# Last turn of a two-layer graph network: the second half of the rows in two quarters of 128 columns

**Trace summary.** One profiled execution on the slowest core, in us unless ns is written; L12 is line 12 of the kernel. 1 busy time (PEld: TensorE's weight loads), 2 busy tenths in 40 slices (PEclk: granted clock), 3 DMA queues, 4 the chain that ended last, 5 costly groups with the idle time before them and its releaser, 6 DMA issues. The chain is left out here.

```text
span 1091.4 us, 25406 instructions
## 1 busy us (share of the span) xinstructions
PE 1079.9 (99%) x10102; PEld 907.3 (83%) x10102; DVE 706.7 (65%) x1318; ACT 542.1 (50%) x980; POOL 290.2 (27%) x277
## 2 busy tenths in 40 slices
PE   9999999999999999999999999999999999999997
PEld 6888788888888888788888888888888888888887
DVE  7785766666676575765756666575765757666544
ACT  5663553625446373563735446363562735546352
POOL 1542231232322223322232322223322222322200
PEclk9999999999999999999999999999999999999999
DMA  7000100100010000100100010000100001010000
GB/s 263 2 24 20 41 24 21 41 20 19 22 40 22 20 19 22 40 22 20 40 13 28 22 40 22 20 19 22 40 22 20 22 18 40 22 35 9 1 20 20
DMA packets 26861, 32.60 MB, mean 30 GB/s; under 512 B 4432, under 2 KB 23376, under 8 KB 26448
## 3 DMA queue, kind: packets, MB, share of 16 engines
q1 hardware_dynamic: 26400, 31.93, 8.8%
q10 hardware_dynamic: 432, 0.26, 0.1%
HBM read 23.80 MB, written 8.39 MB: 29 GB/s over the span
## 5 line engine op out<-in xcount | busy, mean ns | idle before, releaser
L953 ACT ACTIVATE cat_hi<-bank 128x512 fp32r<-128x512 f32 x128 | 76.6, 598 | 127.1 <-PE bank L396 127.1
L916 ACT ACTIVATE T<-bank 128x512 f32<-128x512 f32 x128 | 75.0, 604 | 86.7 <-PE bank L396 86.7
L1086 DVE SCALAR_TENSOR_TENSOR cat_lo<-bank,cat_hi 128x512 fp32r<-128x512 f32 x128 | 86.6, 686 | 39.1 <-ACT cat_hi L953 36.9
L391 PE MATMUL bank<-hT_hi,g_lo 128*128 128x512 f32 x256 | 102.6, 401 | 0.0
L385 PE MATMUL bank<-cat_hi,aw_hi 128*128 128x512 f32 (+1 forms) x272 | 102.4, 377 | 0.0
L384 PE MATMUL bank<-cat_hi,aw_lo 128*128 128x512 f32 (+1 forms) x272 | 102.4, 377 | 0.0
L383 PE MATMUL bank<-cat_lo,aw_hi 128*128 128x512 f32 (+1 forms) x272 | 102.4, 377 | 0.0
L392 PE MATMUL bank<-U_hi,wt_hi 128*128 128x512 f32 x256 | 99.8, 390 | 0.0
L391 PE MATMUL bank<-U_hi,wt_lo 128*128 128x512 f32 x256 | 99.8, 390 | 0.0
L392 PE MATMUL bank<-hT_hi,g_hi 128*128 128x512 f32 x256 | 99.8, 390 | 0.0
L1452 POOL TENSOR_TENSOR probs<-probs,den 128x512 f32<-128x512 f32 x64 | 67.5, 1057 | 119.6 <-DVE den L1177 119.4
(11 more groups left out here) (198 smaller groups left out, 2750.2 us busy)
## 6 DMA issues: line engine op xcount, KB each, us to landing
y<-in_x SPq DMA_DIRECT2D x16, 512.0 KB, 3.5
out<-res SPq DMA_DIRECT2D x15, 512.0 KB, 3.0
x_raw<-in_xT SPq DMA_DIRECT2D x14, 512.0 KB, 3.3
W_nat<-in_Wn SPq DMA_DIRECT2D x1, 1028.0 KB, 7.7
attn_nat<-in_attn SPq DMA_DIRECT2D x1, 1024.0 KB, 9.6
adjS_u<-in_adjS SPq DMA_DIRECT2D x32, 32.0 KB, 2.8
raw_A<-in_AwT SPq DMA_DIRECT2D x1, 1024.0 KB, 8.8
x_second<-in_xT SPq DMA_DIRECT2D x1, 512.0 KB, 10.3
```

Source lines behind the costliest of these rows:

```text
L391: pe.matmul(out, wsel(w[1]), dsel(d[0]), start=first and n == 0, stop=False)
L916: take(act.activation(T[:, n % DC, n // DC, :], bank[:], ACT.Copy), "B", f"T{n}", g)
L953: act.activation(cat_hi[:, n, :], bank[:], ACT.Relu).then_inc(cat_hi_ready, 1)
L1086: return dve.scalar_tensor_tensor(out=out, in0=bank, scalar=bias, in1=hi.bitcast(F32), op0=op, op1=ALU.subtract)
```

**Timings so far.**

| | before |
|---|---|
| time, median of 3 runs (lowest to highest) | 1091.83 us (1091.74 to 1094.41) |
| the profiled execution: its own time | 1093.23 us |
| the profiled execution: its span in the trace | 1091.4 us |
| granted TensorE clock, mean | 0.998 |
| busy share of the span: PE, PEld, DVE, ACT, POOL | 99%, 83%, 65%, 50%, 27% |

**Reference program.**

```python
    def _L1_gnn_ref(h, adj, W, bW, attn, A_w, fc_w, g1_w, g2_w, gbias):
        Wh = jnp.einsum('bni,hoi->bhno', h, W) + bW[None, :, None, :]
        e = jnp.einsum('bhno,hop->bhnp', Wh, attn)
        scores = jnp.einsum('bhnp,bhmp->bhnm', e, Wh)
        A_mat = jnp.tanh(jnp.where(adj[:, None, :, :], scores, 0.0))
        hp = jax.nn.relu(jnp.einsum('bhnm,bhmo->bhno', A_mat, Wh))
        cat = jnp.transpose(hp, (0, 2, 1, 3)).reshape(hp.shape[0], hp.shape[2], -1)
        ha = cat @ A_w.T
        hf = h @ fc_w.T
        coeff = jax.nn.sigmoid(hf @ g1_w.T + ha @ g2_w.T + gbias)
        return hf * coeff + ha * (1.0 - coeff)
    x = _layernorm(x + _L0_gnn_ref(x, adj, adj, ...), axis=-1)
    x = _layernorm(x + _L1_gnn_ref(x, adj, ...), axis=-1)
```

**Patch.** In the last turn, `h_a`, both parts of the gate, the elementwise work and the transposes of the second half of the rows go through in two quarters of 128 rows each (n = 2 and 3), in an order of their own; the first half stays as it was. The last transposes take the finished sum `rT` (before, TensorE added `rT` and `hf` in PSUM with four matmuls each). Moments of row blocks 0 to 2 now come in one part and those of block 3 in another: ScalarE writes blocks 0 to 2, VectorE block 3, GpSimd makes the offset of the first part, and the two stores carry three blocks and one.

```diff
...
 LAST = listed("T0:4 T1:5 T2:6 T3:7 Rp0:0 Rp1:1 T4:4 T5:5 T6:6 T7:7 hf0:4 adj0:5 adj1:6 hf1:2 U000:7 U001:4 U010:5 U011:6 "
-      "U100:0 U101:1 U110:3 U111:2 z00:7 z01:4 z10:5 z11:6 cat0:0 cat1:1 cat2:3 cat3:2 cat4:0 cat5:1 cat6:3 cat7:2 "
-      "ha00:0 ha01:1 ha10:3 ha11:2 R0:7 R10:4 R11:0")
+      "U100:0 U101:1 U110:3 U111:2 z00:7 z01:4 z20:5 z21:6 cat0:0 cat1:1 cat2:3 cat3:2 cat4:0 cat5:1 cat6:3 cat7:2 "
+      "ha00:0 ha01:1 ha20:3 ha21:2 z30:0 z31:1 ha30:3 ha31:2 R0:7 R10:4 R11:5")
 U_TILES = [(q2, c, b) for q2 in range(2) for c in range(DC) for b in range(2)]
...
     return t[:, s * D:s * D + D]
+def quarter_of_graph(t, c, n):
+    return of_graph(t, c, 1)[:, 2 * (n - 2):2 * (n - 2) + 2, :]
 def of_graph(t, c, b):
...
     whole(sp, turn)
-    for s in range(2):
-        sp.wait_ge((out_ready, end_ready)[s], 2)
-        sp.dma_start(out[GROUPS - 1, 2 * s:2 * s + 2].rearrange("p t d -> t p d"),
-                     res[:, 2 * s:2 * s + 2, :]).then_inc(stored, 16)
+    for ready, first, end in ((out_ready, 0, 3), (end_ready, 3, NP)):
+        sp.wait_ge(ready, end - first)
+        sp.dma_start(out[GROUPS - 1, first:end].rearrange("p t d -> t p d"),
+                     res[:, first:end, :]).then_inc(stored, 16)
     sp.wait_ge(stored, 16 * (GROUPS + 1))
...
                     filled(ins, "B", f"z{s}{c}", g)
-    def gate_a_last(g):
+    def h_a_quarter(g, n, c):
+        bank = claim(pe, "B", f"ha{n}{c}", g)
+        for k in range(KC):
+            ins = product(bank[:, 0:P], Aw, (cat_hi, cat_lo), lambda t: t[:, k, c * P:c * P + P],
+                          lambda t: tile_cols(t[:, k, :], n), k == 0, k == KC - 1)
+        filled(ins, "B", f"ha{n}{c}", g)
+    def gate_h_quarter(g, n):
+        for c in range(DC):
+            bank = claim(pe, "B", f"z{n}{c}", g)
+            dense(bank[:, 0:P].rearrange("p (q n) -> p q n", q=2), [
+                (FF, (hT_hi, hT_lo), lambda t, k=k: t[:, k, D + c * P:D + c * P + P],
+                 lambda t, k=k: quarter_of_graph(t, k, n))
+                for k in range(DC)], last=False)
+    def gate_a_quarter(g, n):
         def passes(k, w, d):
             for c in range(DC):
-                ins = pe.matmul(bank_of("B", f"z1{c}", g)[:, 0:D], G2[w][:, k, c * P:c * P + P],
-                                half_cols((haT_hi, haT_lo)[d][:, k, :], 1), start=False, stop=d == 1 and k == DC - 1)
-                if d == 1 and k == DC - 1:
-                    filled(ins, "B", f"z1{c}", g)
+                last = d == 1 and k == DC - 1
+                ins = pe.matmul(bank_of("B", f"z{n}{c}", g)[:, 0:P], G2[w][:, k, c * P:c * P + P],
+                                tile_cols((haT_hi, haT_lo)[d][:, k, :], n), start=False, stop=last)
+                if last:
+                    filled(ins, "B", f"z{n}{c}", g)
         for k in range(DC):
-            pe.wait_ge(haT_hi_ready, g * DC + 2 + k + 1)
+            pe.wait_ge(haT_hi_ready, g * DC + 2 * (n - 1) + k + 1)
             passes(k, 1, 0)
             passes(k, 0, 0)
-            pe.wait_ge(haT_ready, g * DC + 2 + k + 1)
+            pe.wait_ge(haT_ready, g * DC + 2 * (n - 1) + k + 1)
             passes(k, 0, 1)
...
         filled(ins, "B", "R0", g)
-    def res_T_last(g):
...
+    def res_T_quarter(g, n):
+        bank = claim(pe, "B", f"R1{n - 2}", g)
+        for c in range(DC):
+            pe.wait_ge(resT_ready, g * DC + 2 * (n - 1) + c + 1)
+            ins = pe.transpose(bank[:, c * P:c * P + P], tile_cols(rT[:, c, :], n), ident[:])
+        filled(ins, "B", f"R1{n - 2}", g)
     def res_T(g):
...
             gathered(B)
-            for s in range(2):
-                gate_h_half(B, s)
+            gate_h_half(B, 0)
+            gate_h_quarter(B, 2)
             heads_out(B, range(KC))
...
             h_a_half(B, 0, 1)
-            h_a_half(B, 1, 0)
+            h_a_quarter(B, 2, 0)
+            h_a_quarter(B, 2, 1)
+            gate_h_quarter(B, 3)
             gate_a_half(B, 0)
-            h_a_half(B, 1, 1)
+            h_a_quarter(B, 3, 0)
+            gate_a_quarter(B, 2)
+            h_a_quarter(B, 3, 1)
             res_T_first(B)
-            gate_a_last(B)
-            res_T_last(B)
+            res_T_quarter(B, 2)
+            gate_a_quarter(B, 3)
+            res_T_quarter(B, 3)
             return
...
                 take(ins, "B", f"R{p // 2}", g)
-    def res_out_first(g):
+    def h_a_quarter(g, n, c):
+        bank = await_tile(act, "B", f"ha{n}{c}", g)
+        act.activation(tile_cols(haT_hi[:, c, :], n), bank[:, 0:P], ACT.Copy).then_inc(haT_hi_ready, 1)
+    def gate_quarter(g, n):
+        for c in range(DC):
+            bank = await_tile(act, "B", f"z{n}{c}", g)
+            ins = act.activation(tile_cols(th[:, c, :], n), bank[:, 0:P], ACT.Tanh, scale=0.5)
+            take(ins, "B", f"z{n}{c}", g)
+    def res_out_early(g):
         act.wait_ge(stored, g * 16)
         act.wait_ge(from2_ready, g + 1)
-        for p in range(2):
-            act.activation(res[:, p, :], bank_of("B", "R0", g)[:, p * D:p * D + D], ACT.Identity,
+        for p in range(3):
+            bank = bank_of("B", "R0", g)[:, p * D:p * D + D] if p < 2 else bank_of("B", "R10", g)[:, 0:D]
+            act.activation(res[:, p, :], bank, ACT.Identity,
                            bias=from2[:, p:p + 1], scale=rstd2[:, p:p + 1]).then_inc(out_ready, 1)
-    def res_out_last(g):
-        act.wait_ge(from2_ready, g + 2)
-        act.activation(res[:, 3, :], bank_of("B", "R11", g)[:, 0:D], ACT.Identity,
-                       bias=from2[:, 3:4], scale=rstd2[:, 3:4]).then_inc(end_ready, 1)
     def turn(A, B, more):
...
             h_a_half(B, 0, 1)
-            h_a_half(B, 1, 0)
+            h_a_quarter(B, 2, 0)
+            h_a_quarter(B, 2, 1)
             gate_half(B, 0)
-            h_a_half(B, 1, 1)
-            gate_half(B, 1)
-            res_out_first(B)
-            res_out_last(B)
+            h_a_quarter(B, 3, 0)
+            gate_quarter(B, 2)
+            h_a_quarter(B, 3, 1)
+            gate_quarter(B, 3)
+            res_out_early(B)
             return
...
              "B", f"ha{s}{c}", g)
-    def differed(g, s, c):
...
         for c in range(DC):
-            differed(g, 0, c)
+            e, r = half_cols(hf[:, c, :], 0), half_cols(rT[:, c, :], 0)
+            await_taken(dve, "B", f"ha0{c}", g)
+            await_taken(dve, "B", f"z0{c}", g)
+            dve.scalar_tensor_tensor(out=e, in0=half_cols(th[:, c, :], 0), scalar=1.0, in1=e,
+                                     op0=ALU.add, op1=ALU.mult).then_inc(e_ready, 1)
             dve.wait_ge(e_ready, g * DC + c + 1)
-            r = half_cols(rT[:, c, :], 0)
-            dve.tensor_tensor(r, half_cols(hf[:, c, :], 0), r, ALU.add).then_inc(resT_ready, 1)
+            dve.tensor_tensor(r, e, r, ALU.add).then_inc(resT_ready, 1)
+    def h_a_quarter(g, n, c):
+        bank = bank_of("B", f"ha{n}{c}", g)[:, 0:P]
+        dve.wait_ge(haT_hi_ready, g * DC + 2 * (n - 1) + c + 1)
+        low(tile_cols(haT_lo[:, c, :], n), bank, tile_cols(haT_hi[:, c, :], n)).then_inc(haT_ready, 1)
+        part = tile_cols(hf[:, c, :], n)
+        dve.scalar_tensor_tensor(out=part, in0=bank, scalar=-0.5, in1=part, op0=ALU.mult, op1=ALU.add)
+        new = tile_cols(rT[:, c, :], n).rearrange("p (q n) -> p q n", q=2)
+        take(dve.tensor_tensor(new, quarter_of_graph(hT, c, n), bank.rearrange("p (q n) -> p q n", q=2), ALU.add),
+             "B", f"ha{n}{c}", g)
+    def gated_quarter(g, n):
+        for c in range(DC):
+            e = tile_cols(hf[:, c, :], n)
+            await_taken(dve, "B", f"ha{n}{c}", g)
+            await_taken(dve, "B", f"z{n}{c}", g)
+            dve.scalar_tensor_tensor(out=e, in0=tile_cols(th[:, c, :], n), scalar=1.0, in1=e,
+                                     op0=ALU.add, op1=ALU.mult).then_inc(e_ready, 1)
+        for c in range(DC):
+            dve.wait_ge(e_ready, g * DC + 2 * (n - 1) + c + 1)
+            r = tile_cols(rT[:, c, :], n)
+            dve.tensor_tensor(r, tile_cols(hf[:, c, :], n), r, ALU.add).then_inc(resT_ready, 1)
     def row_stats(g, p):
...
         dve.bn_stats(stats2[:, p, :], bank[:, first:first + D]).then_inc(stats2_ready, 1)
-    def variance_half(g, s):
-        part = slice(2 * s, 2 * s + 2)
-        for p in range(2 * s, 2 * s + 2):
+    def variance(g, first, end):
+        part = slice(first, end)
+        for p in range(first, end):
             dve.wait_ge(stats2_ready, g * NP + p + 1)
             dve.bn_aggr(mv2[:, p, :], stats2[:, p, :]).then_inc(mv2_ready, 1)
-        dve.wait_ge(mv2_ready, g * NP + 2 * s + 2)
+        dve.wait_ge(mv2_ready, g * NP + end)
         dve.tensor_scalar(rstd2[:, part], mv2[:, part, 1], EPS, None, ALU.add).then_inc(root2, 1)
-    def offset_half(g, s):
-        part = slice(2 * s, 2 * s + 2)
-        dve.wait_ge(rstd2_ready, g + s + 1)
-        dve.scalar_tensor_tensor(out=from2[:, part], in0=mv2[:, part, 0], scalar=-1.0, in1=rstd2[:, part],
```

(49 more changed lines are left out.)

**Outcome.** Slower: a run takes 0.85% more time than it did.

The kernel after takes 1101.15 us (median of 6 runs, 1099.75 to 1106.04), the kernel before 1092.76 us (median of 6 runs, 1091.74 to 1094.41): 8.4 us longer. The ratio on record is 1.0085 with a 95% interval of 1.007 to 1.0099; the two medians alone give 1.0077.

What follows compares the result with a forecast made beforehand. The prediction took TensorE's matmuls as the bound in the last turn, then a chain of small steps on ScalarE, VectorE and GpSimd. 1091.83 + 6.0 for shorter passes - 1.0 off the chain = 1096.8 us, range 1091.2 to 1100.5.

Steps and rivals of the forecast that it cites:

- What bounds the stage: Last turn: TensorE is the bound, its matmuls starting one behind the other from the first product with `Aw` to 1081.05 us.
- The cost of one pass: Second half of the rows on TensorE: 132 passes of 128 columns at 0.10 us replace 60 at 0.12, 6.0 us more.
- The rival of 0.06 us a pass: TensorE's weight load hides wholly behind the matmul, 0.7 us lost, end at 1091.5 us; chance of within 0.3% 0.31.
- The tail: From 1081.05 us to the last row written, 7.4 us: fewer moments and one normalization behind the last power, 1 us less.
- The sum: Whole kernel: 1091.83 + 6.0 - 1.0 = 1096.8 us; slower by over 0.3% given 0.64.

**Why the prediction was wrong.**

**What bounds the stage: right.** The prediction said that TensorE, starting its passes one behind the other, sets the time up to the last product with `Aw`, and that splitting 256 columns into two passes of 128 would cost time because every pass loads its own 128x128 weights. More passes that cost nearly as much each are the main cause of the 8.4 us: from the first product with `Aw` to the transposes behind the last one the kernel took 20.55 us instead of 12.95, 7.6 us more. With the split of that one product put into the kernel before, and nothing else, the same stretch grew by 4.92 us and the tail not at all; the other 2.7 us are 24 more passes of the gate in this stretch (24 x 0.111). With that product whole again in the kernel after, and the gate's passes reordered to fit, the time fell from 1101.15 to 1095.39 us.

**The cost of one pass: too small.** The prediction took 0.10 us for a pass of 128 columns, leaning on four transposes in plain f32 that it read as 0.09 us each, and so 6.0 us more for 132 short passes in place of 60 long ones. Measured are 0.111 us. Between the first product with `Aw` and the transposes behind the last one there are 96 + 12 + 12 = 120 such passes in place of 48 of 256 columns: 120 x 0.111 - 48 x 0.12 = 7.6 us, as the trace shows. The other 12 of the 132 lie ahead of this stretch. The 0.09 us was a misreading: it divides by four the 0.36 us from the first transpose to the fp32r pass behind the last. The merged row of the four lasts 0.60 us and one of them 0.27, so their starts are 0.33 / 3 = 0.11 us apart, and only the fp32r pass follows the last one after 0.03 us. So the row it used already stood at the price that was then measured; with 0.11 us its sum would have been 132 x 0.11 - 7.2 = 7.3 us.

**The rival of 0.06 us a pass: fell, and so did a lower rate of fp32r.** With the product split into ranges of 64 columns, passes followed each other every 0.112 us at the full clock, as those of 128 did every 0.111. A lower rate per column would have halved the spacing, and weights hidden behind the pass would have halved it too. At a granted clock of 0.50, passes of 64 and of 256 columns both stood 0.21 us apart. What is the same for both widths is the load of 128 columns of weights, so the spacing is put down to it. It is no price of an instruction as such: 128 attention passes of the kernel before, each with 32x64 weights of its own, follow each other in 1.59 us, 0.012 each. But these go to different parts of the array, and no run loaded fewer weight columns in a stream of whole-array passes. So it is argued, and not shown, that the load of the weights sets the 0.111 us. The Trainium skill, page "TensorE: Matmul & The Clock Gate", section "LDWEIGHTS (loading the stationary operand)", gives a load as the number of weight columns over 1.2, in ns, which is 107 ns for 128 columns. By that rule, the 0.111 us of the trace agree at the full granted clock; at 0.50 the passes stood 0.213 us apart, twice that figure. The Trainium skill, same page, "TensorE: Matmul & The Clock Gate", section "Back-to-back issue gap", says that the spacing in a stream is set by load and matmul together and gives 81 ns for 128 columns. Here 111 ns were measured, and the measurement decides.

**The tail, forecast 1.0 us shorter: wrong, it got 0.24 us longer.** From the first transposes behind the last product with `Aw` to the end it took 10.59 us instead of 10.35. The prediction ended its chain at the last row written and expected one normalization behind the last power in place of ScalarE's three rows. But ScalarE still wrote three rows, one behind the other in 1.48 us, and could start them only when the moments of three blocks were through GpSimd's power and its two steps of the offset, 5.72 us behind those transposes. So the last row was written at 7.20 us, before at 7.44: 0.24 us gained and not 1.0. Nor did the gate give time to this chain: its last product has half the columns but still 12 passes, and the tanh started 2.05 us behind those transposes, before 1.96. The block that was split off came earlier with its statistics (4.00 us, before 4.34), but its power waited 0.76 us for GpSimd's work on the other three and started at 5.58 us, before at 5.61; its row was done 0.38 us ahead of ScalarE's last, so this wait did not set the end. Behind the last row the prediction counted no change, and there 0.48 us were lost: that row now belongs to a store of three blocks, 3.4 us from there to the end, before 2.9. With that store taken apart the tail took 10.10 us, in a single run.

**The sum.** Forecast +6.0 - 1.0 = +5.0 us, 1096.8 us; the stretches of the two traces give +7.6 + 0.24 = +7.8 us, and the runs +8.4 with an interval from 7.6 to 10.8. The direction was right; the time lies above the range that ended at 1100.5 us. Of the 4.35 us between 1096.8 and 1101.15, some 2.8 are the two terms above. Another 0.9 is the start of the sum: the prediction started from 1091.83 us, the median of three runs, and six gave 1092.76. The remaining 0.6 us are not traced to a step; two of the six runs of the kernel after took 1106 us, and the median of the other four is 1100.65.

**What to carry to other kernels.**

Splitting the columns of a matmul to shorten the end of a pipeline is paid for per pass, not per column: look up how far apart the shortest passes with weights of the same size start in your trace, multiply by the new number of passes, and only then count what the tail may gain. Read that spacing from starts inside one group of like passes; the step from the group to what follows it can be shorter (here 0.03 us against 0.11). In this kernel a pass of fp32r with 128x128 weights of its own is used well from about 256 columns (0.12 us against 0.111 for 128 or 64). Split the work of the engines behind the matmul if you like, but leave the matmul whole. And look at the store that waits for the last row: here three blocks took 3.4 us from there to the end, one or two 2.9.

**What the runs showed of the hardware.**

With passes of 64 columns the kernel also lost the clock. In the kernel before with the product of the second half split into ranges of 64 columns, TensorE ran 6 us of them back to back at the full granted clock; then the granted clock fell to 0.50 (1.2 GHz) though PE showed no idle time, the passes went from 0.112 to 0.213 us, and it came back only about 34 us later, behind transposes and passes of 256 columns; twelve passes of 256 columns in between (from 1087.60) had not brought it back. Both runs of this kernel show a lower mean clock (0.984 and 0.986); why it fell is not shown. With ranges of 128 columns, and in the kernel after, the clock stayed at 1.00 through the same stretch, as these rows show (stretch, its length, busy us and instructions of PE, PEld, DVE, ACT and POOL, then granted clock, DMA share and GB/s; first the kernel before with ranges of 128, then the kernel after):

```profile
1073.90:1086.00 12.10, 12.10 (x110) 12.10 (x108) 3.78 (x10) 1.51 (x4) 0.00 (x0) 1.00 0.00 0
```

```profile
1078.50:1093.30 14.80, 14.80 (x134) 14.80 (x133) 5.64 (x20) 2.41 (x8) 0.00 (x0) 1.00 0.01 2
```

The fall was not expected: with it that kernel took 30.7 us longer, where 15.6 had been forecast from the spacing alone.
